# A ternary-weight block on eight cores: residual stores moved to ScalarE's DMA queue, loads held behind the first total, gate sums in another order

## Chip, cores and metric

One Trainium2 chip, all 8 cores, each with its own 1024 of the 8192 tokens and all the weights. The time is device microseconds of the slowest core. Each core has TensorE (PE in the profile, its weight loads PEld), VectorE (DVE), ScalarE (ACT), GpSimd (POOL) and SyncE (SP). DMAs are issued from the queues of SP, ACT and POOL.

## What is computed

```
x = layernorm(u + attn(u))          # attn: u @ Wb @ Ws, 8 butterfly levels, @ Wc @ Wm, + D_vec * u
wu, wg, wd = ternary(W_up), ternary(W_gate), ternary(W_down)
out = layernorm(x + (silu(x @ wu.T) * (x @ wg.T)) @ wd.T)

def ternary(w):                     # the value that the forward pass uses
    scale = mean(abs(w)) + 1e-8
    return clip(round(w / scale), -1, 1) * scale
```

u is 8192 x 2048, W_up and W_gate are 8192 x 2048, W_down is 2048 x 8192, all float32. No weight of a matrix can be quantised before all of that matrix has been read once for its mean.

## The kernel before

Each weight matrix is cut into 64 chunks of 128 x 2048 float32 (1 MB). Chunks 0 to 63 are w_up, 64 to 127 w_gate, 128 to 191 w_down. A chunk is read twice: once for the sum of its absolute values, once to be quantised to bf16 (-1, 0, 1) and multiplied. The exceptions are chunks 0 to 7, which stay in SBUF (slot0 to slot7) after they have been summed.

**First stage.** SP's queue loads the 64 chunks of w_up through slot0 to slot7 and the eight token tiles of u into slot8 to slot15 (lines 215 to 228). While these loads run, TensorE, ScalarE, VectorE and POOL do the attention part of each token tile; the normalised x goes as bf16, features on partitions, into s_fm, and the residual z stays as float32 in slot8 to slot15. The chunk sums are shared out: VectorE makes those of `vec` (line 620), ScalarE those of `sca` (line 469), each into a column of acc_u. The last two chunks are summed in parts: slot 6's last in two halves (lines 660 and 503), slot 7's last in four quarters that are loaded by DMAs of their own (line 228, semaphores d_l) and summed by ScalarE (quarters 0 and 2, line 507) and VectorE (quarters 1 and 3, line 664). Then TensorE multiplies a matrix of ones with the 68 columns (line 394), VectorE sums the row out of PSUM (line 678), makes thresholds of it (`threshold`, lines 669 to 673) and quantises chunk 0 in four pieces, each chunk with one compare and one compare-and-subtract (`quant`, lines 685 and 688).

**Product stage.** TensorE runs chunk after chunk (line 418): 32 matmuls of 128 x 512 each into ps[n % 4]. Chunk n waits for its quantisation (v_q) and, for w_up from chunk 4 on, for the silu of chunk n - 4 (a_silu), which frees the PSUM buffer. VectorE quantises chunk n as soon as the product of chunk n - 3 is done (three tern buffers), if its load is there. The loads of chunks 8 and up go from SP's queue through three buffers stq (line 241); the first three are issued as soon as the attention part has released the memory, each later one when the chunk three places before it has been quantised. hid (silu(up), later times gate) fills up chunk by chunk and lies over the slots: hid of chunk n overwrites slot n // 4, so the residual tiles in slot8 to slot13 must be stored to DRAM before chunks 32, 36, ... 52, and slot14 and slot15 before that. POOL's queue makes these eight stores (line 289): tiles 7 and 6 after the thresholds, the others after the products of chunks 8, 14, 20, 26, 32 and 38.

**Sums of w_gate.** While w_up is multiplied, ScalarE sums w_gate (line 519), chunk by chunk, from four buffers: sts0, sts1, and slot15 and slot14 once their tiles are stored. It issues the loads from its own queue (line 511), each when the buffer's chunk has been summed. Its instructions run in the order of the program: two sums first, then silu of chunk n (line 545) and after it zero, one or two sums. The number of sums is written out by hand:

```python
for _ in range(2 if n < 7 else 0 if n in (16, 24, 32, 40, 48) else 1):
```

The sums must be complete before chunk 63's product: TensorE makes the second total there (line 389, into ps[0]), from which the thresholds of w_gate are made directly out of PSUM. The stages of w_gate and w_down, the second normalisation and the output follow the same pattern and come after it.

Of the kernel before, what the change touches and what calls it, by code (L numbers as in the profile page):

```python
# [7 lines left out]
F32, BF16 = mybir.dt.float32, mybir.dt.bfloat16  # L8
AF = mybir.ActivationFunctionType
AXX = mybir.AxisListType.X  # L10
# [3 lines left out]
TT = 8  # L14
# [3 lines left out]
EC = 64  # L18
# [5 lines left out]
def build_core():  # L24
    nc = bass.Bass("TRN2", target_bir_lowering=False, dynamic_dma_scratch_size=8192)
# [11 lines left out]
    out = nc.dram_tensor("out", [T, D], F32, kind="ExternalOutput").ap()  # L37
# [3 lines left out]
    EN = es.enter_context  # L41
# [31 lines left out]
    identb = EN(nc.sbuf_tensor("identb", [128, 128], BF16))  # L73
    ones = EN(nc.sbuf_tensor("ones", [128, 128], F32))
    hc = EN(nc.sbuf_tensor("hc", [128, 12], F32))
    acc_u = EN(nc.sbuf_tensor("acc_u", [128, 68], F32))
    acc_s = EN(nc.sbuf_tensor("acc_s", [128, 2 * EC], F32))
    accr = EN(nc.sbuf_tensor("accr", [128, 4], F32))
    bnst = EN(nc.sbuf_tensor("bnst", [128, TT * 24], F32))
# [86 lines left out]
    gate_buf = [sts[0], sts[1], slot[15], slot[14]]  # L166

    def sum_buf(j):
        return j % 4 if j < 60 else j % 2

    def sum_use(j):
        return len([i for i in range(j) if sum_buf(i) == sum_buf(j)]) + 1
# [14 lines left out]
    def mm_done(n):  # L187

        if n < 2 * EC:
            return t_mm, n + 1  # L190
        b, g = (n - 128) // 16, n % 16
        return (t_bt, 8 * (b + 1)) if g == 15 else (t_mm, n + 1 - b)
# [18 lines left out]
    with nc.Block() as block:  # L211

        @block.sync
        def _(e):
            def load_u(t):
                e.dma_start(out=slot[8 + t][:], in_=u_in[128 * t:128 * (t + 1), :]).then_inc(d_u[t], 16)

            for i in range(EC):
                if i == 1:
                    load_u(0)  # L220
                if i % 6 == 0 and 0 < i < 6 * TT:
                    load_u(i // 6)
                if i >= 8:
                    sum_waits(e, i - 8)
                if i < EC - 1:
                    e.dma_start(out=slot[i % 8][:], in_=wu_in[sum_chunk(i)]).then_inc(d_w[i % 8], 16)
            for q in range(4):
                e.dma_start(out=slot[7][:, 512 * q:512 * (q + 1)],
                            in_=wu_in[7][:, 512 * q:512 * (q + 1)]).then_inc(d_l[q], 16)
            def load_z(n):  # L230
                e.dma_start(out=zb[n][:].rearrange("p (t x) -> p t x", x=512),
                            in_=z_scr[:, :, 512 * n:512 * (n + 1)].rearrange("t p x -> p t x")).then_inc(d_z[n], 16)

            for n in stq_chunks:
                if n == RES:
                    e.wait_ge(t_y, 4 * TT)
                    e.wait_ge(t_sT, 2 * TT)
                    e.wait_ge(t_r, TT)
                if n >= RES + 3:
                    e.wait_ge(v_q, v_q_of(stq_chunks[stq_load(n) - 3]))  # L240
                e.dma_start(out=quant_src(n)[:], in_=chunk_src(n)).then_inc(d_q[stq_load(n) % 3], 16)

                if n == 133:
                    e.wait_ge(*mm_done(127))
                    load_z(0)
                if n == 140:
                    load_z(1)
                if n == 150:
                    e.wait_ge(a_st, 2 * EC)
                    load_z(2)  # L250
                if n == 181:
                    e.wait_ge(*mm_done(177))
                    load_z(3)
            for t in range(TT - 1):
                e.wait_ge(a_o, 3 * (t + 1) if t < TT - 2 else 3 * (TT - 2) + 2)
                e.wait_ge(v_o, t + 1 if t < TT - 2 else TT)
                e.dma_start(out=out[128 * t:128 * (t + 1), :], in_=ost[t][:]).then_inc(d_out, 16)
            for half in range(2):
                if half:
                    e.wait_ge(a_o, 3 * (TT - 2) + 4)  # L260
                else:
                    e.wait_ge(v_o, TT + 2)
                e.dma_start(out=out[128 * (TT - 1):128 * TT, 1024 * half:1024 * (half + 1)],
                            in_=ost[TT - 1][:, 1024 * half:1024 * (half + 1)]).then_inc(d_out, 16)
            e.wait_ge(d_out, 16 * (TT + 1))


        @block.gpsimd
        def _(e):
            e.memset(ones[:], 1.0).then_inc(p_ones, 1)  # L270
            e.wait_ge(d_ident, 16)
            e.tensor_copy(out=identb[:], in_=ident[:]).then_inc(p_idb, 1)
            e.wait_ge(d_wb, 16)
            e.tensor_copy(out=wbq[:], in_=wbf[:]).then_inc(p_wbq, 1)
            for t in range(TT):
                for q in range(4):
                    if t == 0:
                        e.wait_ge(v_dv, q + 1)
                    e.wait_ge(t_ut, 4 * t + q + 1)
                    e.tensor_tensor(out=slot[8 + t][:, 512 * q:512 * (q + 1)],  # L280
                                    in0=slot[8 + t][:, 512 * q:512 * (q + 1)],
                                    in1=dvb[:, 512 * q:512 * (q + 1)], op=ALU.mult).then_inc(p_z, 1)

            e.wait_ge(v_h, 3)
            e.wait_ge(v_z, 4 * TT)
            for k, t in enumerate((7, 6, 0, 1, 2, 3, 4, 5)):
                if k >= 2:
                    e.wait_ge(*mm_done(6 * k - 3))
                e.dma_start(out=z_scr[t], in_=slot[8 + t][:]).then_inc(d_st[t], 16)


        @block.tensor
        def _(e):
# [95 lines left out]
                e.matmul(into[:, 0:1], ones[:], accr[:, m:m + 1], start=True, stop=True).then_inc(t_h, 1)  # L389


            e.wait_ge(v_st, len(vec) + 3)
            e.wait_ge(a_wst, len(sca) + 3)
            e.matmul(ps_r[:, 0:68], ones[:], acc_u[:, 0:68], start=True, stop=True).then_inc(t_h, 1)  # L394
            e.wait_ge(a_sT, 2 * TT)

            for n in range(2 * EC):

# [56 lines left out]
        def _(e):  # L455
# [49 lines left out]
            for q in (0, 2):  # L505
                e.wait_ge(d_l[q], 16)
                e.activation(out=junk[:, 1024 + 256 * q:1536 + 256 * q], in_=slot[7][:, 512 * q:512 * (q + 1)],
                             func=AF.Abs, accum_out=acc_u[:, 64 + q:65 + q]).then_inc(a_wst, 1)

            def load_sum(j):  # L510
                e.dma_start(out=gate_buf[sum_buf(j)][:], in_=sum_src(j)).then_inc(d_s[sum_buf(j)], 16)

            def chunk_sum(j):

                w = gate_buf[sum_buf(j)]
                e.wait_ge(d_s[sum_buf(j)], 16 * sum_use(j))
                if EC - 2 <= j < EC:
                    e.wait_ge(a_st, j)
                e.activation(out=hid[:, T * (EC - 2):T * EC] if EC - 2 <= j < EC else w[:], in_=w[:],  # L519
                             func=AF.Abs, accum_out=acc_s[:, j:j + 1]).then_inc(a_st, 1)  # L520
                k = sum_next(j)
                if k and not EC <= k < EC + 2:
                    e.wait_ge(a_st, j + 1)
                    load_sum(k)

            e.wait_ge(p_z, 4 * TT)
            e.wait_ge(t_r, TT)
            load_sum(0)
            load_sum(1)
            e.wait_ge(d_st[7], 16)  # L530
            load_sum(2)
            e.wait_ge(d_st[6], 16)
            load_sum(3)
            chunk_sum(0)
            chunk_sum(1)
            j = 2
            for n in range(EC):
                e.wait_ge(t_mm, n + 1)
                if n == 0:
                    e.wait_ge(v_h, 3)  # L540
                if 32 <= n < 56 and n % 4 == 0:
                    e.wait_ge(d_st[n // 4 - 8], 16)
                if n >= 56 and n % 4 == 0:
                    e.wait_ge(a_st, 60 if n == 56 else EC)
                e.activation(out=hid[:, T * n:T * (n + 1)], in_=ps[n % 4][:], func=AF.Silu,  # L545
                             scale=col(0, 2)).then_inc(a_silu, 1)
                for _ in range(2 if n < 7 else 0 if n in (16, 24, 32, 40, 48) else 1):
                    if j < EC:
                        chunk_sum(j)
                        j += 1  # L550
# [22 lines left out]
        def _(e):  # L573
# [82 lines left out]
            for i in range(6 * TT, EC - 2, 2):  # L656
# [2 lines left out]
            e.wait_ge(d_w[6], 16 * 8)  # L659
            e.tensor_reduce(out=acc_u[:, 62:63], in_=slot[6][:, 0:1024], axis=AXX,  # L660
                            op=ALU.add, apply_absolute_value=True).then_inc(v_st, 1)
            for q in (1, 3):
                e.wait_ge(d_l[q], 16)
                e.tensor_reduce(out=acc_u[:, 64 + q:65 + q], in_=slot[7][:, 512 * q:512 * (q + 1)], axis=AXX,  # L664
                                op=ALU.add, apply_absolute_value=True).then_inc(v_st, 1)

            def threshold(m, total):
# [7 lines left out]
                e.wait_ge(v_h, 3 * m + 3)  # L675

            e.wait_ge(t_h, 1)
            e.tensor_reduce(out=accr[:, 0:1], in_=ps_r[:, 0:68], axis=AXX, op=ALU.add).then_inc(v_red, 1)
            e.wait_ge(v_red, 1)
            threshold(0, accr)  # L680

            def quant(n, lo=0, hi=CH):

# [136 lines left out]
```

## Time and profile before

| | us |
|---|---|
| median of 3 runs | 1583.97 (1582.93 to 1585.15) |
| profiled execution, its own time | 1586.83 |
| its span, slowest core (core 4) | 1585.3 |
| spans of all cores | 1582.6 to 1585.3 |
| TensorE busy | 1410.8 (89%) |
| VectorE, ScalarE busy | 947.0 (60%), 484.3 (31%) |
| POOL busy | 48.9 (3%) |
| DMA queues, share of 16 engines: SP, ACT, POOL | 54.1%, 26.1%, 1.3% |

The span runs from the first to the last instruction of the slowest core; the profiled execution's own time is 1.5 us more. Busy time alone says nothing of what the run waits for; the chain of work that ended last does, since each piece of it began when the one before released it. The granted clock of TensorE is given as a share of 2.4 GHz: 1.00 or 0.50 (1.2 GHz).

### The profile page before, as it was taken

The page shows a single profiled execution, that of the slowest core. Times are in us where ns is not written, and L with a number is a line of the kernel's source. Part 1 is how long each engine was busy: PE and PEld are TensorE (multiplying, and loading weights), DVE is VectorE, ACT ScalarE, POOL GpSimd, SP SyncE. Part 2 cuts the span into 40 slices and gives each one's busy share as a digit, 9 for nine tenths or more (in the row PEclk, how much of TensorE's full clock was granted, in tenths as well). Part 3 has the DMA queues.
Part 4 walks back from the last instruction along what each step waited for, and adds up shares of the span by engine and source line. Part 5 has one row for each costly group of instructions (what it writes and reads, how often), then busy time and mean ns, then how long its engine had stood idle before and what let it go on. Part 6 is the DMA issues. An engine that isn't in the chain of part 4 may idle for free.

```text
span 1585.3 us, 17181 instructions; the slowest of 8 cores (1582.6 to 1585.3 us)
## 1 busy us (share of the span) xinstructions
PE 1410.8 (89%) x6600; PEld 656.2 (41%) x6600; DVE 947.0 (60%) x725; ACT 484.3 (31%) x527; POOL 48.9 (3%) x47
## 2 busy tenths in 40 slices
PE   7333208999999999999999999999999999999997
PEld 3222103444444444444444444444444444444443
DVE  3755536555555455556776677667655755756675
ACT  2655433644444434423333333331011010000104
POOL 1222100000000000000000000000000000000000
PEclk9666558999999999999999999999999999999998
DMA  9999999999999999669999999995556644444645
GB/s 293 337 336 334 333 331 301 335 324 325 326 320 325 326 329 306 209 193 328 327 327 327 326 327 329 320 315 195 185 183 196 192 173 153 143 155 159 202 143 213
DMA packets 62738, 428.12 MB, mean 270 GB/s; under 512 B 6577, under 2 KB 6833, under 8 KB 11969
## 3 DMA queue, kind: packets, MB, share of 16 engines
q1 hardware_dynamic: 42464, 283.13, 54.1%
q10 hardware_dynamic: 19042, 135.51, 26.1%
q0 software_dynamic: 1152, 8.39, 1.3%
q8 instruction: 53, 0.87, 0.2%
q14 instruction: 27, 0.22, 0.0%
HBM read 410.23 MB, written 16.78 MB: 269 GB/s over the span
## 4 chain that ended last, share of the span: by engine, by line
PE 86%; DMA 10%; DVE 1%; issue 1%; ACT 1%; SPq 0%; ACTq 0%; DVEq 0%
PE ps L418 56%; PE ps L427 28%; DMA slot<-w_up 6%; DMA slot<-u 3%; PE ps_u L358 1%; DMA dv_s<-d_vec 1%; ACT slot L469 1%; PE ps_u L299 0%; PE ps_f L329 0%; PE ps_r L369 0%; DVE bnst L637 0%; DVE acc_u L620 0%; DVE slot L633 0%; PE ps_s L343 0%; PE ps_y L382 0%
## 5 line engine op out<-in xcount | busy, mean ns | idle before, releaser
L418 PE MATMUL ps<-s_fm,tern 128*128 128x512 bf16 x4096 | 886.3, 380 | 1.9 <-DVE tern L688 1.9
L418 PEld LDWEIGHTS ps<-s_fm,tern 128*128 128x128 bf16 x4096 | 401.2, 98 | 486.1 <-issue 4.6
L685 DVE TENSOR_SCALAR tern<-stq,hc 128x2048 bf16<-128x2048 f32 x178 | 229.0, 1286 | 450.5 <-PE ps L418 245.0
L688 DVE SCALAR_TENSOR_TENSOR tern<-stq,hc,tern 128x2048 bf16<-128x2048 f32 x178 | 418.6, 2352 | 18.6
L427 PE MATMUL ps<-tern,hid 128*128 128x512 bf16 x1920 | 414.7, 379 | 0.0
L519 ACT ACTIVATE sts<-sts 128x2048 f32<-128x2048 f32 x96 | 183.4, 1910 | 324.6 <-DMA sts<-w_down 262.7
L427 PEld LDWEIGHTS ps<-tern,hid 128*128 128x128 bf16 x1920 | 187.8, 98 | 226.8 <-issue 0.5
L559 ACT ACTIVATE z<-z,nmr,rstd 128x512 f32<-128x512 f32 x32 | 23.0, 800 | 390.6 <-DMA z<-z_scr 390.6
L545 ACT ACTIVATE hid<-ps,hc 128x1024 bf16<-128x1024 f32 x64 | 71.1, 1114 | 142.1 <-PE ps L418 129.2
L358 PE MATMUL ps_u<-ident_s,slot 128*128 128x128 f32 x128 | 30.6, 420 | 79.8 <-DMA slot<-u 75.0
L469 ACT ACTIVATE slot<-slot 128x2048 f32<-128x2048 f32 x37 | 70.5, 1911 | 56.8 <-DMA slot<-w_up 56.8
L726 DVE SCALAR_TENSOR_TENSOR hid<-ps,hc,hid 128x1024 bf16<-128x1024 f32 x64 | 81.8, 1279 | 0.0
L519 ACT ACTIVATE slot<-slot 128x2048 f32<-128x2048 f32 x30 | 57.2, 1908 | 47.4 <-DMA slot<-w_gate 45.5
L620 DVE TENSOR_REDUCE acc_u<-slot 128x1 f32<-128x2048 f32 x22 | 50.2, 2282 | 28.2 <-DMA slot<-w_up 28.1
L358 PEld LDWEIGHTS ps_u<-ident_s,slot 128*128 128x128 f32 x128 | 24.4, 220 | 87.0 <-issue 86.4
L394 PE MATMUL ps_r<-acc_u,ones 128*128 128x68 f32 x2 | 0.7, 436 | 54.6 <-DVE acc_u L664 54.6
L280 POOL TENSOR_TENSOR slot<-slot,dvb 128x512 f32<-128x512 f32 x32 | 39.6, 1268 | 108.6 <-PE ps_u L358 108.6
L628 DVE CAST rb<-ps_r 64x128 bf16<-64x128 f32 x8 | 2.3, 283 | 52.7 <-PE ps_r L369 52.7
L427 PE MATMUL ps<-ternx,hid 128*128 128x512 bf16 x128 | 27.8, 379 | 0.0
L694 DVE SCALAR_TENSOR_TENSOR z<-ps,hc,z 128x512 f32<-128x512 f32 x32 | 22.1, 745 | 6.9 <-PE ps L427 6.9
L487 ACT CAST ufm<-ps_u 128x512 bf16<-128x512 f32 x32 | 18.6, 585 | 24.2 <-PE ps_u L358 24.1
L633 DVE TENSOR_TENSOR slot<-slot,ps_y 128x512 f32<-128x512 f32 x32 | 20.7, 684 | 8.0 <-PE ps_y L382 6.7
(88 smaller groups left out, 325.1 us busy)
## 6 DMA issues: line engine op xcount, KB each, us to landing
sts<-w_down ACTq DMA_DIRECT2D x64, 1024.0 KB, 10.1
stq<-w_down SPq DMA_DIRECT2D x64, 1024.0 KB, 5.9
slot<-w_up SPq DMA_DIRECT2D x63, 1024.0 KB, 23.7
stq<-w_gate SPq DMA_DIRECT2D x62, 1024.0 KB, 10.2
stq<-w_up SPq DMA_DIRECT2D x56, 1024.0 KB, 15.2
sts<-w_gate ACTq DMA_DIRECT2D x34, 1024.0 KB, 20.1
slot<-w_gate ACTq DMA_DIRECT2D x30, 1024.0 KB, 24.1
slot<-u SPq DMA_DIRECT2D x8, 1024.0 KB, 28.3
```

Source lines behind the costliest of these rows:

```text
L280: e.tensor_tensor(out=slot[8 + t][:, 512 * q:512 * (q + 1)], in0=slot[8 + t][:, 512 * q:512 * (q + 1)], in1=dvb[:, 512 * q:512 * (q + 1)], ...
L358: tp = e.transpose(ps_u[k % 2][:, 128 * j:128 * (j + 1)], slot[8 + t][:, 128 * c:128 * (c + 1)], ident[:])
L418: mm = e.matmul(pp[:, 512 * h:512 * (h + 1)], tern[n % 3][:, 128 * c:128 * (c + 1)], s_fm[:, T * c + 512 * h:T * c + 512 * (h + 1)], start ...
L427: mm = e.matmul(ps[t // 2][:, 512 * (t % 2):512 * (t % 2 + 1)], hid[:, T * (4 * g + k) + 128 * t:T * (4 * g + k) + 128 * (t + 1)], tern_of ...
L469: e.activation(out=(w if i < EC - RES else junk)[:], in_=w[:], func=AF.Abs, accum_out=acc_u[:, i:i + 1]).then_inc(a_wst, 1)
L519: e.activation(out=hid[:, T * (EC - 2):T * EC] if EC - 2 <= j < EC else w[:], in_=w[:], func=AF.Abs, accum_out=acc_s[:, j:j + 1]).then_inc ...
L545: e.activation(out=hid[:, T * n:T * (n + 1)], in_=ps[n % 4][:], func=AF.Silu, scale=col(0, 2)).then_inc(a_silu, 1)
L559: e.activation(out=zb[b][:, 512 * t:512 * (t + 1)], in_=zb[b][:, 512 * t:512 * (t + 1)], func=AF.Identity, scale=rstd1[:, t:t + 1], bias=n ...
L620: e.tensor_reduce(out=acc_u[:, i:i + 1], in_=slot[i % 8][:], axis=AXX, op=ALU.add, apply_absolute_value=True).then_inc(v_st, 1)
L685: e.tensor_scalar(out=dst[:, lo:hi], in0=src[:, lo:hi], scalar1=col(m, 1), scalar2=None, op0=ALU.is_lt).then_inc(v_qa, 1)
L688: e.scalar_tensor_tensor(out=dst[:, lo:hi], in0=src[:, lo:hi], scalar=col(m, 0), in1=dst[:, lo:hi], op0=ALU.is_gt, op1=ALU.subtract).then_ ...
L726: e.scalar_tensor_tensor(out=hid[:, T * i:T * (i + 1)], in0=ps[i % 4][:], scalar=col(1, 2), in1=hid[:, T * i:T * (i + 1)], op0=ALU.mult, o ...
```

## The change

Five edits:

- The eight stores of the residual leave POOL's queue for ScalarE's. Those of tiles 7 and 6 stand between the first gate loads, before any silu; those of tiles 0 to 5 follow the silu of chunks 3, 9, 15, 21, 27 and 33.
- SP issues its first stq load only when all parts of w_up have been summed.
- The fourth quarter of the last chunk is summed half by VectorE (256 columns) and half by ScalarE. The first 64 columns of acc_u are summed by VectorE ahead of the quarters into accr. TensorE adds that column and the five single ones of the last chunk in PSUM by products of ones with one column each; the thresholds read that PSUM value, without VectorE's sum.
- Between these products, before and after them, TensorE makes 6, 4, 1, 1 and 3 matmuls of 128 x 512 (`keep_awake`) whose results nobody reads.
- The gate sums follow silu in another pattern: none before silu of chunk 0 and none after it, then one a chunk, two at 8, 22, 44 and 54. Their buffers rotate by four to sum 55, by three to 61, then by two, and the waits of silu on the sums move to chunks 56, 60 and 62.

```diff
@@ def sum_buf(j):
-        return j % 4 if j < 60 else j % 2
+        return j % 4 if j < 56 else (j - 56) % 3 if j < 62 else j % 2
@@ sync
                 if n == RES:
+                    e.wait_ge(v_st, len(vec) + 3)
+                    e.wait_ge(a_wst, len(sca) + 4)
@@ gpsimd
             e.wait_ge(v_h, 3)
-            e.wait_ge(v_z, 4 * TT)
-            for k, t in enumerate((7, 6, 0, 1, 2, 3, 4, 5)):
-                if k >= 2:
-                    e.wait_ge(*mm_done(6 * k - 3))
-                e.dma_start(out=z_scr[t], in_=slot[8 + t][:]).then_inc(d_st[t], 16)
@@ tensor
-            e.wait_ge(v_st, len(vec) + 3)
-            e.wait_ge(a_wst, len(sca) + 3)
-            e.matmul(ps_r[:, 0:68], ones[:], acc_u[:, 0:68], start=True, stop=True).then_inc(t_h, 1)
             e.wait_ge(a_sT, 2 * TT)
+            def keep_awake(k):
+                for i in range(k):
+                    e.matmul(ps[3][:, 0:512], identb[:], s_fm[:, 512 * i:512 * (i + 1)], start=True, stop=True)
+            e.wait_ge(d_w[5], 16 * 8)
+            keep_awake(6)
+            e.wait_ge(d_w[6], 16 * 8)
+            keep_awake(4)
+            e.wait_ge(v_red, 1)
+            e.matmul(ps_r[:, 0:1], ones[:], accr[:, 0:1], start=True, stop=False)
+            for q in range(4):
+                if q % 2:
+                    e.wait_ge(v_st, len(vec) + 2 + q // 2)
+                else:
+                    e.wait_ge(a_wst, len(sca) + 2 + q // 2)
+                e.matmul(ps_r[:, 0:1], ones[:], acc_u[:, 64 + q:65 + q], start=False, stop=False)
+                if q % 2 == 0:
+                    keep_awake(1)
+            e.wait_ge(a_wst, len(sca) + 4)
+            e.matmul(ps_r[:, 0:1], ones[:], acc_u[:, 68:69], start=False, stop=True).then_inc(t_h, 1)
+            keep_awake(3)
@@ scalar
+            e.wait_ge(d_l[3], 16)
+            e.wait_ge(a_wst, len(sca) + 1)
+            e.activation(out=junk[:, 0:256], in_=slot[7][:, 1792:2048], func=AF.Abs,
+                         accum_out=acc_u[:, 68:69]).then_inc(a_wst, 1)
...
+            def store_z(t):
+                e.dma_start(out=z_scr[t], in_=slot[8 + t][:]).then_inc(d_st[t], 16)
+            e.wait_ge(v_z, 4 * TT)
             load_sum(0)
+            store_z(7)
             load_sum(1)
+            store_z(6)
             e.wait_ge(d_st[7], 16)
             load_sum(2)
             e.wait_ge(d_st[6], 16)
             load_sum(3)
-            chunk_sum(0)
-            chunk_sum(1)
-            j = 2
+            j = 0
...
-                if n >= 56 and n % 4 == 0:
-                    e.wait_ge(a_st, 60 if n == 56 else EC)
+                if n in (56, 60, 62):
+                    e.wait_ge(a_st, {56: 56, 60: 62, 62: EC}[n])
                 e.activation(out=hid[:, T * n:T * (n + 1)], in_=ps[n % 4][:], func=AF.Silu,
                              scale=col(0, 2)).then_inc(a_silu, 1)
-                for _ in range(2 if n < 7 else 0 if n in (16, 24, 32, 40, 48) else 1):
+                if n % 6 == 3 and n < 36:
+                    store_z(n // 6)
+                for _ in range(0 if n == 0 else 2 if n in (8, 22, 44, 54) else 1):
@@ vector
+            e.wait_ge(v_st, len(vec) + 1)
+            e.wait_ge(a_wst, len(sca) + 1)
+            e.tensor_reduce(out=accr[:, 0:1], in_=acc_u[:, 0:64], axis=AXX, op=ALU.add).then_inc(v_red, 1)
             for q in (1, 3):
                 e.wait_ge(d_l[q], 16)
-                e.tensor_reduce(out=acc_u[:, 64 + q:65 + q], in_=slot[7][:, 512 * q:512 * (q + 1)], axis=AXX,
+                e.tensor_reduce(out=acc_u[:, 64 + q:65 + q],
+                                in_=slot[7][:, 512 * q:1024 if q == 1 else 1792], axis=AXX,
                                 op=ALU.add, apply_absolute_value=True).then_inc(v_st, 1)
...
             e.wait_ge(t_h, 1)
-            e.tensor_reduce(out=accr[:, 0:1], in_=ps_r[:, 0:68], axis=AXX, op=ALU.add).then_inc(v_red, 1)
-            e.wait_ge(v_red, 1)
-            threshold(0, accr)
+            threshold(0, ps_r)
```

## Rows read from the trace of the kernel before

**Rows 1.** The page's first line.

```profile
span 1585.3 us, 17181 instructions; the slowest of 8 cores (1582.6 to 1585.3 us)
```

**Rows 2.** The chain that ended last, core 4: start us, us, what.

```profile
245.50 437.10 PE ps L418 x2016
...
1137.01 433.57 PE ps L427 x2008
```

**Rows 3.** The same chain, 216 to 256 us, finer.

```profile
218.19 23.69 DMA slot<-w_up
...
241.97 0.70 DVE acc_u L664
...
242.91 0.68 PE ps_r L394 x2
...
243.68 0.24 DVE accr L678
...
244.02 0.15 DVE hc L669
```

**Rows 4.** Timeline, core 4, 205 to 262 us: start us, us, engine, line, operation.

```profile
219.00 8.30 SPq L241 DMA_DIRECT2D stq<-w_up  x3
...
233.87 1.91 ACT L469 ACTIVATE junk<-slot 128x2048 bf16<-128x2048 f32 x1 [4.56 <-DMA slot<-w_up]
...
237.25 1.22 DVE L660 TENSOR_REDUCE acc_u<-slot 128x1 f32<-128x1024 f32 x1 [4.51 <-DMA slot<-w_up]
...
240.62 0.63 ACT L507 ACTIVATE junk<-slot 128x512 bf16<-128x512 f32 x1 [1.57 <-DMA slot<-w_up]
...
241.16 0.19 ACT L507 ACTIVATION_READ_ACCUMULATOR junk<-slot 128x1 f32 x1
...
242.88 0.50 PEld L394 LDWEIGHTS ps_r<-acc_u,ones 128*128 128x128 f32 x2 [54.87 <-issue]
...
250.94 2.35 DVE L688 SCALAR_TENSOR_TENSOR tern<-slot,hc,tern 128x2048 bf16<-128x2048 f32 x1
...
261.41 1.29 DVE L685 TENSOR_SCALAR tern<-slot,hc 128x2048 bf16<-128x2048 f32 x1 [0.81 <-PE ps L418]
```

**Rows 5.** Windows, core 4: busy us by engine (instructions), granted clock, DMA share, GB/s.

```profile
215.00:240.00 25.00, 0.00 (x0) 0.00 (x0) 8.76 (x5) 9.12 (x12) 0.00 (x0) 0.50 0.98 322
245.00:249.00 4.00, 3.50 (x9) 1.30 (x10) 3.69 (x7) 0.00 (x0) 1.19 (x2) 0.50 1.00 340
249.00:252.00 3.00, 3.00 (x15) 1.29 (x14) 2.90 (x3) 0.00 (x0) 0.00 (x0) 0.96 1.00 421
80.50:85.40 4.90, 4.88 (x27) 4.09 (x28) 0.00 (x0) 2.34 (x4) 3.68 (x4) 0.50 1.02 343
85.40:88.00 2.60, 2.03 (x26) 1.34 (x24) 0.96 (x3) 1.46 (x2) 1.27 (x2) 1.00 0.98 318
```

**Rows 6.** Timeline, core 4, at the total of w_gate.

```profile
682.23 0.41 PEld L389 LDWEIGHTS ps<-accr,ones 128*128 128x128 f32 x2
...
682.83 0.16 DVE L669 TENSOR_SCALAR hc<-ps 128x1 f32<-128x1 f32 x1 [10.06 <-PE ps L389]
```

**Rows 7.** Timeline, core 4: ScalarE's first silu and the sum after it; POOL's third store.

```profile
267.50 1.11 ACT L545 ACTIVATE hid<-ps,hc 128x1024 bf16<-128x1024 f32 x1
268.51 1.91 ACT L519 ACTIVATE slot<-slot 128x2048 f32<-128x2048 f32 x1
...
317.09 0.98 POOL L289 DMA_DIRECT2D z_scr<-slot  x1 [70.90 <-PE ps L418]
```

**Rows 8.** Waits of TensorE on core 1, 262 to 400 us: total, times, longest.

```profile
PE ps L418 <- ACT hid L545: 2.4, 3, 1.7
```

**Rows 9.** Windows as in rows 5, core 4.

```profile
450.00:500.00 50.00, 50.00 (x233) 22.69 (x232) 25.00 (x15) 21.12 (x20) 0.98 (x1) 1.00 0.99 318
...
600.00:683.00 83.00, 83.00 (x387) 37.80 (x386) 40.17 (x26) 32.40 (x33) 0.00 (x0) 1.00 0.74 236
300.00:600.00 300.00, 300.00 (x1392) 135.99 (x1391) 156.65 (x87) 130.83 (x129) 6.26 (x6) 1.00 0.99 326
```

More of the change, by code:

```diff
@@ L75, in build_core @@
     hc = EN(nc.sbuf_tensor("hc", [128, 12], F32))
-    acc_u = EN(nc.sbuf_tensor("acc_u", [128, 68], F32))
+    acc_u = EN(nc.sbuf_tensor("acc_u", [128, 69], F32))
     acc_s = EN(nc.sbuf_tensor("acc_s", [128, 2 * EC], F32))
```

## The prediction

> **What bounds the kernel now.** I read the spans of the cores first: they lie within 3 us of each other, and nothing but the slowest, core 4, counts [rows 1]. Then the chain of work that ended last, over the whole run: from 245.50 us on it is TensorE alone, 2016 matmuls in 437.10 us, and still TensorE in the last long piece [rows 2]. That is 0.2168 us a matmul (437.10 / 2016), the full-clock pace, without a gap. So after its start this stream can be moved but not shortened on core 4; what can change is when it starts, how fast its first chunk runs, and whether the change makes a hole in it.
>
> The same chain just before the start shows what the start waits for: the last quarter of w_up, which lands at 241.88, then VectorE's sum of it, the matmul of the total, a sum out of PSUM and the thresholds [rows 3]; the first pieces of the quantisation follow. From 241.88 to the first matmul at 245.50 there are 3.6 us of short steps, and ahead of them only transfers. The timeline shows the neighbours of these steps [rows 4] and the windows give the granted clock and the DMA rate [rows 5].
>
> **The held loads.** SP issues three 1 MB loads of w_up for the stq buffers right behind the quarters of slot 7, from 219.00 on [rows 4]. They can only slow the last quarters. How much: half of slot 6 begins to be summed at 237.25, when its load has landed, and the last quarter lands at 241.88, so this last 1 MB (1.05 million bytes) took 4.6 us, where the rate of 215 to 240, 322 GB/s, gives 3.3 us [rows 3 to 5]. The difference, some 1.3 us, is what I put down to packets of the next loads. Lower bound 0: the three loads may run only on DMA engines that have finished their share. Upper bound: at 421 GB/s, the highest rate in these windows [rows 5], the megabyte takes 2.5 us, a gain of 2.1 us. I take 1.5, a little above the difference, because the end of slot 6 must profit as well. What is late next: the stq loads now go out at about 240.5 instead of 219. Chunks 0 to 7 lie in their slots, so the first stq chunk is quantised after eight chunks of 6.94 us (32 matmuls), about 289 us; three megabytes and what ACT issues with them need some 22 us, so they have landed by 263. Nothing else is queued behind the new wait on SP. Cost 0; the cover is 26 us.
>
> The DMA page of the Trainium skill (DMA: Bandwidth & Descriptors, Queues, rings and completion order) says that each DMA engine takes the descriptors of one queue in ring order; by it the held loads, which stand behind the quarters in SP's own queue, never went ahead of them, and holding them would give nothing but what a shared memory gives. By that the sum would be 1.1 and not 2.6 us; the trace of before shows a slow last megabyte but not whose packets slowed it, so it stands below as a rival.
>
> **The chain of totals.** Removed: the sum out of PSUM, from 243.68 to the thresholds at 244.02, 0.34 us [rows 3]. The last quarter is summed in two halves: VectorE needs 0.70 us for 512 columns and 1.22 for 1024 [rows 3, 4], so about 0.43 for 256; ScalarE 0.63 for 512 with a read of the accumulator that ends 0.72 after the start (240.62 to 241.34) [rows 4], so about 0.51 for 256. The later of the two ends some 0.18 us sooner than the 0.70. TensorE: today from the weight load at 242.88 to the reader at 243.68 is 0.80 us with a cold clock; the same step with one column and the full clock, in the total of w_gate, is 0.60 (682.23 to 682.83) [rows 4, 6]. But now two such products stand one behind the other after the last landing, and the second's weight loads (0.41 us for the pair [rows 6]) are only partly hidden: +0.3. The thresholds read PSUM directly; I add 0.1. Sum: 0.34 + 0.18 + 0.2 - 0.3 - 0.1 = 0.3 us with a warm TensorE, 0.1 with a cold one. Bounds -0.2 and 0.6. The new sum of 64 columns on VectorE falls between slot 6 and the quarters, where VectorE idles; the earlier partial products do too. Cost 0.
>
> **The clock.** The matmuls of 245 to 249 run at the lower clock (granted 0.50 of 2.4 GHz, 1.2 GHz): nine of them, then it is full [rows 5]. The 15 extra 512-column matmuls of keep_awake and the small products stand in the time from the landing of slot 5's last load (its sum starts at 233.87 [rows 4]), some 10 us before the start, so TensorE works for most of it. In the trace 4.9 us of work at 80.5 to 85.4 ran at 0.50, and the next window had 1.00 [rows 5]. What that is worth is bounded by VectorE, not by TensorE: chunk 1 is ready at 250.94 + 2.35 = 253.3 [rows 4]. Chunk 1's product ended at 261.2, seen by VectorE at 261.41 after a wait for it [rows 4], so it began at 261.2 - 6.94 = 254.3. Gain 0.9 us at most, less the semaphore's 0.15: 0.8; bounds 0 and 0.9. From there the stream is as before. The matmuls of keep_awake end before the first quantised piece is ready (about 1.9 us after the total's product, three matmuls of 0.43 even when cold). Cost 0.
>
> **The stores of the residual.** Eight stores leave POOL's queue for ScalarE's. Two go out with the first gate loads, at about 241. Until 262 the DMA engines then have three stq loads, two gate loads and two stores, 7.3 million bytes, some 22 us at 340 GB/s [rows 5]. ScalarE waits for both stores before its first silu, so that comes at about 264; before it was at 267.50, behind two gate sums [rows 7], and TensorE needs it only when the fifth chunk begins, 28 us after the start, 271. Cover 7 us; with it gone each further us is a stall. The other six cost ScalarE at most what POOL takes to issue one, 0.98 us [rows 7], in periods of 6.94 us in which it works 3.2 (1.11, 1.91 and a read of 0.19) [rows 4, 7]. Each stands ahead of a gate load in the same queue and delays it by one megabyte, 3.2 us alone, 6.4 when SP's queue shares the engines.
>
> **The pace of the gate sums.** Before, nine extra sums in the first seven chunks keep the DMA full from 262 on; on cores 1 and 6 that is paid, ScalarE waits for a gate load and TensorE for its silu, 2.4 us on core 1 [rows 8]. Core 4 has no such wait. The new order has no extra sum before chunk 8, so between about 263 and 291 the DMA gets one gate load a chunk and one store: about 5.5 million bytes where it could carry 9. All loads and stores must still be in before chunk 63 is quantised: that begins at 682.2 today [rows 6], so at 679.6, and 3.7 for the quantisation and 2 for a landing go off, 674. The 64 gate loads, 56 of w_up and 8 stores are 134.2 million bytes, of which 7.3 are there by 262 and 5.5 by 291. Left: 121 million in the 383 us until 674, which is 317 GB/s. The trace gives 326 in the mean of 300 to 600, 318 in the weakest 50 us of it, and 236, with a quarter of the DMA time unused, in 600 to 683 [rows 9]. So it fits, with 3% to spare: gain 0, cost 0 on the slowest core, and cores 1 and 6 get 2.4 us that the maximum doesn't show.
>
> **Sum.** 1.5 + 0.3 + 0.8 = 2.6 us earlier. The profiled execution took 1586.83 us with a span of 1585.3; the median of the runs is 1583.97, 2.9 lower. Every term is an absolute shift of the start, so I take it off the median of 1584.0: 1581.4 us. A measurement of this kernel tells 0.2%, 3.2 us, from no change; the forecast lies inside.
>
> **Rivals.** First, the held loads were hidden anyway: they used only idle engines. For it speaks the full DMA share before and after; against it the 4.6 us of the last megabyte. Then 1.1 us is left: 1582.9. Second, the clock does not hold, because the spell before the start is made of small pieces; the chain then gains 0.1: 1.6 us, 1582.4. Third, a larger gain: the held loads give their 2.1 and the slow end of slot 6 another 0.7, since the slowest core is slowest by just this wait, and the chain 0.6: 3.5 or more, 1580.4. Fourth, slower: the gate loads come too late. The place is ScalarE's queue from chunk 20 on, where a sum that waits for its load holds up the silu behind it, as it did on core 1. It decides from a mean rate of 317 GB/s downward; each GB/s below costs 383 / 317 = 1.2 us. At 312, 6 us: with the 2.6 gained, 1584.0 - 2.6 + 6 = 1587.4. Against it: 3% of room and the four-chunk lead of silu; for it, 11 us of DMA time unused at the start and one queue less. That the first two stores land late and hold up the first silu needs 7 us and is the same stall in an earlier place; it is counted with the fourth.
>
> **Chances.** Forecast 0.47, hidden loads 0.14, clock 0.09, larger gain 0.18, slower 0.12. The forecast's own range is 1579.9 to 1583.0, by the bounds of its terms and the 1 us that the median of the runs can be off. The range of 8 in 10 takes in the first three rivals and half of the slow case: 1579.2 to 1585.5. Faster by over 0.2% needs under 1580.8: the larger gain, and a third of the forecast's own spread, 0.34. Slower needs over 1587.1: 0.08. The rest, 0.58, is within.
>
> **What would show it.** Right: the last w_up quarter lands at about 240.4 on core 4 and the last MB takes 3.3 us or less; the first matmul of w_up comes 1.8 us earlier, with granted clock 1.00; chunk 1 starts 8.0 us after it and not 8.8; the chain is TensorE without a piece of ScalarE from there; the DMA shows a dip between 263 and 291. Wrong: waits of TensorE for hid (silu) on the slowest core, a clock of 0.50 after the start, the last quarter landing at 241.9 as before, or a stall ahead of chunk 63.

## The result and the profile after

| | before | after |
|---|---|---|
| median, us | 1583.76 | 1578.99 |
| ratio, 95% interval | | 0.9970, 0.9959 to 0.9981 |
| profiled execution, us | 1586.83 | 1579.70 |
| its span, slowest core | 1585.3 | 1578.1 (core 2) |

The change makes the kernel 4.8 us faster, 3 to 6.5 by the interval. The forecast was 2.6 us, and the median lies 0.2 us below the predicted range. A second comparison in another job gave 3.9 us, so the miss is some 1.3 to 2.2 us. One run of the kernel after took 1847.54 us, with the clock of one die at 0.80 to 0.81; such slow runs fall on old and new kernels alike, and all ratios, and the medians in the table of experiments, leave them out (this median would be 1578.90 without it).

The chain that ended last on core 2 of the kernel after, 205 to 247 us (start us, us, what), answers to [rows 3]:

```profile
209.30 22.73 DMA slot<-w_up
...
232.17 1.87 PE ps L393 x4
234.03 0.41 PE ps_r L400 x2
234.44 0.43 PE ps_r L406 x2
234.87 0.45 PE ps L393
235.32 0.65 PE ps_r L406 x4
235.97 0.45 PE ps L393
236.41 0.22 PE ps_r L406 x2
236.63 0.44 PE ps_r L410 x2
...
237.17 0.16 DVE hc L699
```

It no longer passes through the last quarter. It goes from the last load of slot 6 (landed at 232.03) straight into TensorE: four extra matmuls (line 393), then the six products of one column (lines 400, 406 and 410) with two extra matmuls between them, one behind the other without a gap. The last quarter's sums are done meanwhile, as the timeline of the same core shows:

```profile
232.12 1.22 DVE L686 TENSOR_REDUCE acc_u<-slot 128x1 f32<-128x1024 f32 x1 [4.46 <-DMA slot<-w_up]
...
234.74 0.42 DVE L693 TENSOR_REDUCE acc_u<-slot 128x1 f32<-128x256 f32 x1 [0.40 <-DMA slot<-w_up]
...
235.11 0.19 ACT L527 ACTIVATION_READ_ACCUMULATOR junk<-slot 128x1 f32 x1
...
236.49 0.56 PE L410 MATMUL ps_r<-acc_u,ones 128*128 128x1 f32 x2
...
238.66 23.59 PE L434 MATMUL ps<-s_fm,tern 128*128 128x512 bf16 x101 [0.30 <-DVE tern L716]
```

From the start of slot 6's half sum to the start of the last quarter's sum the last megabyte takes 2.6 us (232.12 to 234.74), where it took 4.7 (237.25 to 241.97) [rows 3, 4]. But the partial sum that is ready at 235.30 is multiplied only at 236.49: a slow TensorE is 1.2 us behind. The windows of the same core (columns as in [rows 5]):

```profile
231.00:234.00 3.00, 2.45 (x7) 0.58 (x5) 1.70 (x3) 1.76 (x4) 0.00 (x0) 0.50 0.40 154
234.00:237.00 3.00, 3.00 (x16) 2.82 (x16) 0.75 (x2) 1.23 (x4) 0.00 (x0) 0.50 0.01 3
237.00:245.00 8.00, 7.68 (x27) 2.81 (x27) 7.19 (x13) 0.00 (x0) 0.00 (x0) 0.74 0.81 267
...
262.00:290.00 28.00, 27.84 (x129) 12.71 (x130) 14.82 (x10) 18.84 (x19) 0.00 (x0) 1.00 0.83 286
290.00:600.00 310.00, 308.53 (x1410) 140.52 (x1437) 163.04 (x90) 143.62 (x141) 0.00 (x0) 1.00 0.99 328
```

Two things are to be seen: the DMA engines stand idle from 234 to 237 (share 0.01), which is the hold at work; and the granted clock is still 0.50 when the first product runs, in spite of the 15 extra matmuls.

On the whole chip I compare five stretches, read from the traces of all eight cores (means, us):

| kernel | slot 6 landed | last megabyte | last quarter to first product | first chunk | products from chunk 1 to the end |
|---|---|---|---|---|---|
| before, first profile | 235.8 | 4.45 | 3.72 | 8.92 | 1320.8 |
| before, second profile (e1_same) | 232.1 | 4.18 | 3.72 | 8.81 | 1320.5 |
| after | 231.5 | 2.82 | 3.49 | 8.48 | 1319.7 |
| after, second profile (g1_changed) | 231.3 | 2.79 | 2.93 | 8.05 | 1319.8 |

The last megabyte is taken between the starts of the two sums, as above, the first chunk from the start of its first matmul to the end of its last. On two cores of each profile of the kernel before, the record of the very first product is missing: there the third column is some 0.4 us too long and the fourth as much too short (0.1 in the mean). Their sum is right.

The first column warns of the profile that the prediction was read from: its load stream was 3.7 us slower than another execution of the same kernel. The last column is where the forecast had nothing: 1319.7 us is a stream without a hole, and before, some cores have 0.7 to 3.4 us more. Which cores, changes: cores 1, 6, 2 and 3 in the first profile, 5, 6, 7 and 3 in the second.

### The profile page after: what moved, and what is told of

It is laid out like the page before. It is cut to its first block, busy times and chain, and to the rows that moved or that the text cites. A ratio compares the mean times of both kernels' runs of the same rounds, so it can differ in the third digit from the quotient of the medians.

```text
span 1578.1 us, 17239 instructions; the slowest of 8 cores (1574.1 to 1578.1 us)
## 1 busy us (share of the span) xinstructions
PE 1420.9 (90%) x6625; PEld 661.5 (42%) x6625; DVE 946.1 (60%) x725; ACT 481.4 (31%) x529; POOL 42.0 (3%) x39
## 4 chain that ended last, share of the span: by engine, by line
PE 87%; DMA 8%; DVE 2%; issue 1%; SPq 0%; ACT 0%; ACTq 0%; DVEq 0%
PE ps L434 56%; PE ps L443 28%; DMA slot<-u 5%; DMA slot<-w_up 3%; PE ps_u L355 1%; DVE acc_u L646 1%; DVE bnst L663 1%; DMA dv_s<-d_vec 1%; PE ps_r L366 0%; PE ps_u L296 0%; DVE slot L659 0%; PE ps_f L326 0%; PE ps_s L340 0%; PE ps_y L379 0%; PE ps L393 0%
## 5 line engine op out<-in xcount | busy, mean ns | idle before, releaser
L393 PE MATMUL ps<-s_fm,identb 128*128 128x512 bf16 x15 | 7.2, 618 | 44.3 <-DMA slot<-w_up 44.3
```

## Experiments

All in five rounds against the kernel before. A job has a chip of its own, so the kernels of one job compare best. The ratio is not the quotient of the two medians; by it a gain can be 0.8 us more or less than by the medians, and a step of under 1 us between two kernels is therefore not to be trusted.

| job, kernel | median | before | ratio, 95% interval |
|---|---|---|---|
| 1 e1_same: before, unchanged | 1583.06 | 1582.84 | 0.9998, 0.9986 to 1.0009 |
| 1 e2_hold: the hold alone | 1590.26 | 1582.84 | 1.0043, 1.0029 to 1.0056 |
| 1 e3_no_hold: changed, no hold | 1580.42 | 1582.84 | 0.9980, 0.9968 to 0.9993 |
| 1 e4_pool_stores: changed, stores from POOL | 1578.89 | 1582.84 | 0.9971, 0.9959 to 0.9983 |
| 2 f1_order: ScalarE's new order alone | 1582.87 | 1582.91 | 0.9998, 0.9989 to 1.0008 |
| 2 f3_old_chain: order and hold | 1579.92 | 1582.91 | 0.9985, 0.9976 to 0.9994 |
| 2 f2_no_awake: and the new chain | 1579.73 | 1582.91 | 0.9980, 0.9971 to 0.9989 |
| 2 f4_early_warm | 1578.76 | 1582.91 | 0.9975, 0.9966 to 0.9984 |
| 3 g1_changed: the change | 1579.29 | 1583.21 | 0.9971, 0.9959 to 0.9983 |
| 3 g2_more_awake | 1577.63 | 1583.21 | 0.9964, 0.9951 to 0.9977 |
| 3 g3_fast_sums | 1590.92 | 1583.21 | 1.0046, 1.0031 to 1.0060 |
| 3 g4_three_extras | 1579.54 | 1583.21 | 0.9976, 0.9966 to 0.9987 |
| 4 h1_chain_only: chain and extra matmuls alone | 1584.35 | 1583.10 | 1.0008, 0.9999 to 1.0018 |
| 4 h2_single_first: sums' order and hold | 1580.67 | 1583.10 | 0.9985, 0.9975 to 0.9994 |

**e1_same.** No edit.

> The kernel before, once more, to see how far its load stream varies from execution to execution. In the two profiles slot 6's last load landed at 237.2 us before (slowest core) and at 232.0 after, a difference that lies upstream of every edit. Theory A (the load stream varies by some us between executions, and about half of that difference is chance): the ratio is 1.000 within 0.0015, and slot 6's half sum begins anywhere from 233 to 237. Theory B (something in the changed program makes the loads faster): slot 6's half sum begins at 236 to 237 again.

The ratio is 1.000, and slot 6's half sum begins at 233.02 on the slowest core. Theory A holds: most of the 5 us between the two first profiles upstream of the edits is chance. (It is more than the half that was said: the other seven cores begin still earlier, from 231.3 on.)

**e2_hold.**

```diff
                 if n == RES:
+                    e.wait_ge(v_st, len(vec) + 3)
+                    e.wait_ge(a_wst, len(sca) + 3)
```

> The kernel before with the held loads alone. Theory A: the last megabyte of w_up takes 2.7 us instead of 4.7, and the time falls by 2 us or a little more (ratio 0.9985 to 0.9988). Theory B: the same 2 us. Rival C (the held loads are what delays the whole end of the stream, as the stq packets of the fast DMA engines slow the last megabytes of the slow ones and of the other cores): 4 us or more, ratio under 0.9976, most of the whole gain.

All expectations of the time fell: it is 7.4 us slower. The last megabyte did come faster (2.8 us), but the waits of core 6, the slowest, from 240 to 400 us (total, times, longest) show a new hole:

```profile
ACT slot L521 <- DMA slot<-w_gate: 16.5, 5, 5.3
...
ACT sts L521 <- DMA sts<-w_gate: 14.7, 7, 4.6
PE ps L420 <- ACT hid L547: 9.2, 3, 7.1
```

ScalarE in the timeline of the same core, with the old double sums behind each silu:

```profile
299.76 1.11 ACT L547 ACTIVATE hid<-ps,hc 128x1024 bf16<-128x1024 f32 x1 [0.51 <-ACT slot L521]
302.63 1.91 ACT L521 ACTIVATE sts<-sts 128x2048 f32<-128x2048 f32 x1 [1.76 <-DMA sts<-w_gate]
...
307.77 1.91 ACT L521 ACTIVATE sts<-sts 128x2048 f32<-128x2048 f32 x1 [3.14 <-DMA sts<-w_gate]
...
310.29 1.11 ACT L547 ACTIVATE hid<-ps,hc 128x1024 bf16<-128x1024 f32 x1 [0.51 <-ACT sts L521]
314.62 1.91 ACT L521 ACTIVATE slot<-slot 128x2048 f32<-128x2048 f32 x1 [3.22 <-DMA slot<-w_gate]
...
321.95 1.91 ACT L521 ACTIVATE slot<-slot 128x2048 f32<-128x2048 f32 x1 [5.32 <-DMA slot<-w_gate]
...
324.46 1.11 ACT L547 ACTIVATE hid<-ps,hc 128x1024 bf16<-128x1024 f32 x1 [0.51 <-ACT slot L521]
```

Two silus stand 14 us apart, where a chunk takes 6.9: each sum waits for its load, and the silu that TensorE needs waits behind two of them. The hold moved three megabytes of loads into the time from 235 on, when the hold ends; the double sums want that DMA time. That is argued from this trace; g3_fast_sums and h2_single_first test it.

**e3_no_hold.** The changed kernel without the two new waits of SP.

> The changed kernel without the held loads. Theory A: it loses the 2 us of the hold, 1581 to 1582 us, last megabyte 4.5 us. Rival C: it loses 4 us and stands within 1 us of the kernel before.

Measured 1580.4 us, a little under theory A's 1581 to 1582, and 4.5 us for the last megabyte, as it said. In this job the hold is worth 1.5 us (against e4_pool_stores). Rival C falls.

**e4_pool_stores.**

```diff
@@ gpsimd
+            e.wait_ge(v_z, 4 * TT)
+            for k, t in enumerate((7, 6, 0, 1, 2, 3, 4, 5)):
+                if k >= 2:
+                    e.wait_ge(*mm_done(6 * t + 3))
+                e.dma_start(out=z_scr[t], in_=slot[8 + t][:]).then_inc(d_st[t], 16)
@@ scalar
-            store_z(7)
-            store_z(6)
-                if n % 6 == 3 and n < 36:
-                    store_z(n // 6)
```

> The changed kernel with its eight stores on POOL's queue again, tiles 7 and 6 after the thresholds and the others after the products of chunks 3, 9, ... 33. Theory A: 1579 us as the changed kernel, since TensorE never waits for hid on the slowest core in either. Theory B (a POOL DMA queue in the program slows the load stream): slot 6's half sum begins some 2 us later and the time rises by 2 us or more.

1578.9 us, slot 6 landed at 231.4 in the mean: theory A, theory B falls. No difference in time is measured. The traces do differ: ScalarE's first instruction for silu, a table load, begins at 255.7 to 261.5 us here and at 259.4 to 264.2 in the kernel after.

**f1_order.** The kernel before with the new ScalarE block, POOL's stores removed, nothing else.

> The kernel before with ScalarE's new order alone (gate sums, buffers, stores on its queue), neither the hold nor the new chain of totals. Theory A (the waits of TensorE for silu, which fall on other cores from execution to execution, do show in the maximum over the cores): no core has a product stream longer than 1319.8 us, where before up to half of the cores have 1 to 3 us more, and the time falls by 1 to 2 us (ratio 0.9987 to 0.9994). Rival B (the prediction's step: the slowest core has no such wait, so nothing is gained): ratio 1.000.

No product stream is over 1319.8 us, as theory A said, but the time is the same (ratio 0.9998, so a gain of 1.7 us at most): rival B's number. The waits vanish in this profile, and the time of the slowest core does not fall measurably.

**f3_old_chain** and **f2_no_awake** take parts of the change off again: f2 the four `keep_awake` calls, f3 also the single products, the halved quarter and the threshold out of PSUM.

> The changed kernel with the old single product of 68 columns, VectorE's sum and whole quarters, no extra matmuls: the hold and the new order are left. Theory A: from the last quarter to the first product 3.7 us, first chunk 8.9, time 0.5 to 1 us over the changed kernel, so hold and order together are 4 of the 4.8 us. Rival B (the chain and the clock are half of the gain): 2 us over it.

> The changed kernel without the 15 extra matmuls. Theory A (the clock is lower at the start on most cores with them too; they are worth little): first chunk 8.9 us instead of 8.5, from the last quarter to the first product 3.4 to 3.6 us, and the time within 0.7 us of the changed kernel, since the matmuls between the partial products are gone too. Rival B (they are worth the 0.8 us and more of the prediction): 1 us or more slower than the changed kernel.

Order and hold together give 3.0 us by the medians (2.4 by the ratio), the chain 0.2 (0.8) more, and the extra matmuls 0.7 (1.4) more, against g1_changed on another chip; the intervals overlap. Last quarter to first product is 3.72 us in f3 and 3.50 in f2, first chunk 8.7 and 8.9: theory A in the traces of both. The time does not decide: f3 is 0.9 us over g1_changed by the medians (theory A) and 2.2 by the ratio (rival B), f2 0.7 and 1.4.

**f4_early_warm.**

```diff
+            e.wait_ge(d_w[4], 16 * 8)
+            keep_awake(7)
             e.wait_ge(d_w[5], 16 * 8)
-            keep_awake(6)
+            keep_awake(10)
...
-                if q % 2 == 0:
-                    keep_awake(1)
```

> The changed kernel with 7 extra matmuls after slot 4's last load, 10 instead of 6 after slot 5's, and none between the partial products. Theory A (the clock rises only after TensorE has worked without a pause for some us, and the matmuls between the products held up a slow TensorE): granted clock 1.00 from about 232 us on all cores, last quarter to first product 2.8 us on all cores, first chunk 8.0 us; the time falls to 1578.0 or less, 0.9 us under the changed kernel. Rival B (the clock falls again in the gaps): first chunk 8.5 us or more, no gain.

Half right. Last quarter to first product is 2.84 us on all cores, but the first chunk takes 8.4 us, nearly rival B's 8.5: the records have the clock up between 228.5 and 233 us and on seven of eight cores down again at 235 to 238. 1578.76 us is 4.2 under the kernel before, and the changed kernel is 3.9 under it.

**g1_changed.** The changed kernel again.

> The changed kernel once more, for its place beside the variants of this job. Theory A (hold 2.7 us with the new order, chain 0.5, extra matmuls 0.8 to 1): ratio 0.9970 to 0.9978, 1578.6 to 1579.2 us. Rival B (the 4.8 us of the first comparison hold): ratio 0.9970 or less.

0.9971, 1579.3 us: theory A's ratio, with rival B's 0.9970 well inside the interval. The gain is 3.9 us here. One core of this profile shows a wait that the first profile of the change did not have. Core 6, 240 to 290 us (waits), and ScalarE ahead of its first silu (timeline):

```profile
ACT L570 <- DMA z_scr<-slot: 28.9, 1, 28.9
...
PE ps L435 <- ACT hid L570: 0.7, 1, 0.7
```

```profile
264.21 1.28 ACT L570 ACT_TABLE_LOAD   x1 [28.93 <-DMA z_scr<-slot]
265.50 2.12 ACT L570 ACTIVATE hid<-ps,hc 128x1024 bf16<-128x1024 f32 x2
```

The second store landed at 263.67, and TensorE's fifth chunk stood still for 0.7 us behind it. The same wait is there on core 2 of f4_early_warm (0.4 us) and of g2_more_awake (0.5).

**g2_more_awake.**

```diff
+            e.wait_ge(d_w[4], 16 * 8)
+            keep_awake(7)
             e.wait_ge(d_w[5], 16 * 8)
-            keep_awake(6)
+            keep_awake(12)
             e.wait_ge(d_w[6], 16 * 8)
-            keep_awake(4)
+            keep_awake(6)
...
-            keep_awake(3)
+            keep_awake(6)
```

> The changed kernel with 7 extra matmuls after slot 4's last load, 12 after slot 5's, 6 after slot 6's and 6 instead of 3 after the total; the two between the partial products stay. Theory A (with 17 early ones and none between the products the clock rose by 230 us and fell again at 235 to 238 us, as TensorE had too little to do in the last 5 us before the first product): the clock stays at 1.00 on most cores, last quarter to first product 2.9 us, first chunk 8.0 us, time 1578.0 to 1578.5. Rival B: the six matmuls after the total delay the first product where the clock is low, and nothing is gained.

Theory A. The windows of core 5, its slowest:

```profile
228.00:231.00 3.00, 2.85 (x8) 0.81 (x7) 1.37 (x1) 0.58 (x1) 0.00 (x0) 0.50 0.83 269
231.00:234.00 3.00, 3.00 (x15) 1.23 (x13) 1.14 (x1) 2.52 (x5) 0.00 (x0) 0.90 0.32 125
234.00:237.00 3.00, 2.99 (x22) 2.23 (x21) 1.53 (x7) 1.89 (x7) 0.00 (x0) 1.00 0.04 14
237.00:245.00 8.00, 7.33 (x33) 2.82 (x32) 7.36 (x12) 0.00 (x0) 0.00 (x0) 1.00 0.71 241
```

From 231.6 on at the latest the clock is full and stays so, on all eight cores; last quarter to first product 2.84 us, first chunk 7.87 in the mean. It has the lowest time of all, 1577.6 us, 1.7 under the change in the same job, though the intervals overlap.

**g3_fast_sums.** The changed kernel with the old numbers of sums.

```diff
-                for _ in range(0 if n == 0 else 2 if n in (8, 22, 44, 54) else 1):
+                for _ in range(2 if n < 7 else 0 if n in (16, 24, 32, 40, 48) else 1):
```

> The changed kernel, its hold included, with the old number of sums after each silu (two up to chunk 6, none at 16, 24, 32, 40 and 48). Theory A (the loss of the hold alone came from the early double sums: ScalarE stands at a sum whose load is late, with a silu behind it that TensorE needs): TensorE waits 2 to 9 us for hid between 260 and 330 us on most cores, and the time is 3 us or more over the changed kernel. Rival B (the loss came from the two sums ahead of the first silu, or from the POOL queue): no such waits, time as the changed kernel.

Theory A, and more than it said: 11.6 us over the changed kernel. All eight cores have streams of 1327.7 to 1335.0 us. Waits of core 6, 240 to 400 us:

```profile
ACT sts L539 <- DMA sts<-w_gate: 17.4, 6, 6.4
...
ACT slot L539 <- DMA slot<-w_gate: 16.2, 4, 6.9
...
PE ps L434 <- ACT hid L569: 8.9, 2, 6.0
```

**g4_three_extras.** The same line with `n in (22, 44, 54)`.

> The changed kernel without the double sum at chunk 8: the gate sums run one chunk later until 22, and all later ones too, so that chunk 63's sum comes one chunk period later. Theory A (the prediction's reckoning left some 3% of the DMA rate to spare, 10 us at the end): still no wait of TensorE, same time. Rival B (no room is left): TensorE waits ahead of chunk 63 or for silu, 2 us or more.

No product stream is over 1319.8 us, so the room that the prediction reckoned with is there. The median is 0.2 us higher than the changed kernel's, which is nothing.

**h1_chain_only.** The changed kernel without the hold and with the gate sums and stores of before.

> The kernel before with the new chain of totals and the extra matmuls alone; ScalarE's order, POOL's stores and the early stq loads as before. Theory A (with the old order each us by which the product stream starts earlier is partly given back as waits for silu, since the loads do not come earlier): product stream of some cores 1 to 5 us over 1319.8, time within 1 us of the kernel before, ratio 0.9994 to 1.0006. Rival B (the waits depend on the stq loads alone, and an earlier start keeps its gain): 1 to 2 us faster, ratio 0.9988 to 0.9994.

Theory A's mechanism, and more of it than it said: from the last quarter to the first product 3.3 us instead of 3.7 and a first chunk of 8.55, but no gain. 1.0008 is a loss of 1.3 us, with almost nothing just inside its interval, and the longest stream has 8.3 us more, not 5. Core 0, the slowest, waits for what it starts earlier (waits, 240 to 700 us):

```profile
ACT sts L542 <- DMA sts<-w_gate: 32.5, 10, 5.9
ACT slot L542 <- DMA slot<-w_gate: 24.6, 9, 4.9
...
PE ps L437 <- ACT hid L572: 6.2, 2, 5.4
```

**h2_single_first.** e2_hold with the new numbers of sums, buffers and waits of silu; the stores stay in POOL's queue at their old places.

> The kernel before with the hold and the new order of the gate sums, the stores still on POOL's queue at their old places, the chain of totals old. Theory A (the order of the sums is all that the hold needs): no product stream over 1319.9 us, time 2.5 to 3 us under the kernel before, ratio 0.9980 to 0.9985, as with the stores on ScalarE's queue. Rival B (the place of the stores matters too): 1 us or more slower than that.

Theory A: 0.9985, to the digit what the stores on ScalarE's queue gave (f3_old_chain), no stream over 1319.8 us. The order of the sums decides: the hold without it costs 7.4 us, the two together gain 2.4.

## Why the prediction missed

**The held loads** were sized right: 1.5 us was said, and the last megabyte takes 2.8 us where it took 4.2 to 4.5 in the mean. In time the hold is worth 1.5 us in job 1 and 3.0 in job 2 (order alone to order and hold). The first rival, that the loads were hidden anyway, falls. The Trainium skill (DMA: Bandwidth & Descriptors, Queues, rings and completion order) has each DMA engine take the descriptors of one queue in ring order. The landings do not speak against it, but what the prediction drew from it, a gain of possibly nothing, did not come. Each load lands in 16 parts. On core 4 before, the parts of the last quarter land from 233.6 to 241.9 us, and parts of the first stq load from 236.1 on: the quick ones had gone on to the loads that nobody needed yet while one part of the quarter was still out. With the hold they land from 230.8 to 234.6 (core 2 after). One reading of the prediction was off by a slip: the first stq chunk is quantised at 289.04, as it said, but that is six chunk periods after the start, not eight. The cover stands.

**The chain of totals**: 0.3 with a fast clock, 0.1 with a slow one was said. Without the extra matmuls it is 0.2 us in the traces (3.72 to 3.50) and 0.2 to 0.8 in time. The step that said that the extra matmuls cost nothing was wrong: with the slow clock they and the fp32 products make a queue on TensorE, and four cores of the first profile need 4.0 us, more than before (3.6); the others 2.8 to 3.5.

**The clock** was taken for full at the start. In the first profile it was so on one core of eight, which is one of the signs of being wrong that the prediction named. The first chunk gained 0.4 us there and 0.8 in g1_changed; 0.8 was said. The second rival was the truer one for most cores of that profile.

**The stores**: their landing was right, their cover was not. ScalarE waited for the second one until 263.1 us (264 was said). But the cover of 7 us was nearly gone: with the earlier start, and a table load of 1.28 us ahead of silu, the first silu ended at 266.0 on that core and the fifth chunk began at 267.6, 1.6 us later, and on core 6 of g1_changed TensorE waited 0.7 us. In time no difference between the two queues is measured (e4_pool_stores).

**The pace of the gate sums** is the step that failed, as far as the runs show: "gain 0, cost 0 on the slowest core, and cores 1 and 6 get 2.4 us that the maximum doesn't show". Of the room the prediction was right (TensorE waits behind no gate sum, not even in g4_three_extras), though the dip was shallower than said: 286 GB/s from 262 to 290, 8.0 million bytes and not 5.5. Wrong was to put the waits for silu at nothing because one core in one execution had none. Other cores have them in the next execution, and the product stream lost 0.9 us to them in the mean of the cores. The old order had no slack either, so what starts the stream earlier is given back: no gain and perhaps 1.3 us lost instead of the chain's (h1_chain_only), 7.4 lost instead of the hold's (e2_hold). With the new order these waits are gone and the later edits keep their gain; what is left is the short wait behind the stores.

**The sum.** The forecast's own terms measured in the traces of all cores, two profiles each, are last megabyte 1.5, last quarter to first product 0.5, first chunk 0.6: together 2.6 us, just what was said, in part by luck, as the clock gave less than its term and the chain with its extra matmuls more. The waits for silu, which the forecast put at 0, are 0.9 more, 3.5 in all. The time fell 3.9 and 4.8. The 0.9 is not shown as a gain by itself: the order alone gave 0.0, with 1.7 within its interval. The spans of all eight cores, averaged over the same runs, are steadier than the slowest core alone (a standard error of some 0.3 us). By them the order alone gains 0.4 us, the hold 2.0 (f1 to f3) or 1.4 (e3 to e4), chain and extra matmuls 2.0 (f1 to e3) or 1.5 (f3 to e4), all of it 3.9; the chain alone with the old order gains 0.7 there, while the slowest core loses 1.1. So what makes up the last 0.4 to 1.3 us stays open. One lead: slot 6 landed at 230.9 to 231.6 us in the mean of the cores in the ten profiles with the new chain, at 231.2 to 232.3 in the five others (the first profile of before left out), though no edit touches what lies ahead of it. Whether these 0.6 us are chance is not shown.

**The rivals.** The third, a larger gain, was the truest by its time (1580.4), but not by its terms: it adds up to 3.4 and not 3.5 or more, has no term for the clock, and of the chain's 0.6 the traces show 0.5, with the extra matmuls. The fourth, slower, had the right place and mechanism, but for the order that the change removed. The forecast's own range, 1579.9 to 1583.0, is narrower than the bounds of its terms: 2.1, 0.6 and 0.9 with the 1 us of the median reach 1579.4.

## What to carry to other kernels

An earlier start of a stream pays only if what feeds it has slack: ask of each wait behind the start whether it gets tighter, and look at all cores and a second execution before calling a schedule harmless: a wait that the slowest core does not have today can be its own tomorrow. In an engine whose queue mixes sums that wait for loads with results that another engine needs, put no more sums between two results than the DMA brings in that time. Loads that are not needed for 40 us may be held back behind the last ones that are, but here it paid only together with that.

## What the hardware showed

- With the hold the last four 256 KB quarters land 0.67 us apart on nearly every core, the DMA engines idle after them (share 0.01); in the two profiles of the kernel before 0.6 to 1.9 us apart.
- TensorE at 0.50 was busy 2.45 us of 231 to 234 and all of 234 to 237, mostly fp32 products of one column, and the clock did not rise before 241 (after, core 2). On cores 1 and 7 of that profile, with the same instructions, it was 1.00 from 235 to 237, and down again (0.71 and 0.58 in the mean) from 237 to 239. In g2_more_awake (core 5), 2.85 us of 228 to 231 in 128x512 matmuls, and it was full from 231.6.
- Where a stall of TensorE came, the clock fell with it: e2_hold's core 6 had 11.6 busy us from 310 to 330 us at a mean of 0.84.
